# Four-layer decoder: value products of the last self-attention cut into two column halves, and two loops of TensorE work reordered

**Profiler page.** The page is one execution under the profiler, slowest core; times in us unless marked ns, Lnnn a source line. Parts: engine busy times, 40 slices in busy tenths (PEclk is TensorE's granted clock), DMA queues, the critical chain, the costliest instruction groups (busy, mean ns, idle before and its releaser), DMA issues.

```text
span 1661.9 us, 35781 instructions
## 1 busy us (share of the span) xinstructions
PE 1621.5 (98%) x15298; PEld 1098.9 (66%) x15298; DVE 1114.3 (67%) x1974; ACT 750.1 (45%) x1297; POOL 239.8 (14%) x429
## 2 busy tenths in 40 slices
PE   9999999999998899999999999999999999999998
PEld 5574377777755666654377777764566767777765
DVE  3726889999566753266889999535445289999633
ACT  2223466666313541143366666312444366666411
POOL 0011200000010312011200000010455000000030
PEclk9999999999999999999999999999999999999999
DMA  9302020000040011050020000060300220000010
GB/s 281 85 15 82 1 78 2 2 2 2 15 175 1 2 61 38 1 146 36 1 97 2 2 2 2 2 242 0 64 2 1 115 90 2 2 2 2 2 45 11
DMA packets 35522, 71.10 MB, mean 43 GB/s; under 512 B 25359, under 2 KB 29775, under 8 KB 31433
## 3 DMA queue, kind: packets, MB, share of 16 engines
q1 hardware_dynamic: 35240, 68.71, 12.6%
q10 hardware_dynamic: 126, 0.11, 0.0%
HBM read 68.36 MB, written 0.46 MB: 41 GB/s over the span
## 4 chain that ended last, share of the span: by engine, by line
PE 89%; DVE 6%; ACT 2%; POOL 1%; issue 1%; DMA 0%; DVEq 0%; POOLq 0%; ACTq 0%
PE ps L1124 14%; PE ps L1137 14%; PE ps L1037 13%; PE ps L361 9%; PE ps L1503 9%; PE ps L948 3%; PE ps L2601 3%; PE ps L1152 3%; PE ps L529 2%; PE ps L1963 2%; PE ps L958 1%; POOL arena L1797 1%; PE ps L2628 1%; PE ps L984 1%; PE ps L969 1%
## 5 line engine op out<-in xcount | busy, mean ns | idle before, releaser
L1238 ACT ACTIVATE arena<-ps,softmax_stats 128x1500 f32<-128x1500 f32 x168 | 254.0, 1512 | 195.4 <-DVE softmax_stats L1319 193.4
L1137 PEld LDWEIGHTS ps<-arena,ctx_pos 125*64 125x64 f32 x4608 | 222.3, 137 | 58.4 <-issue 56.8
L1124 PE MATMUL ps<-ident,arena 64*125 64x64 f32 x4032 | 239.6, 271 | 1.9 <-ACT arena L1238 1.6
L1137 PE MATMUL ps<-arena,ctx_pos 125*64 125x128 f32 (+1 forms) x4608 | 240.5, 262 | 0.0
L1124 PEld LDWEIGHTS ps<-ident,arena 64*125 64x125 f32 x4032 | 227.2, 186 | 17.0 <-issue 13.5
L1037 PE MATMUL ps<-ctx_feat,arena 64*128 64x500 f32 x1008 | 233.2, 596 | 0.0
L1245 ACT COPY arena<-ps 125x512 f32<-125x512 f32 x336 | 172.5, 599 | 78.3 <-PE ps L1124 78.3
L1317 DVE TENSOR_REDUCE softmax_stats<-ps 128x1 f32<-128x500 f32 x252 | 170.7, 678 | 51.8 <-PE ps L1037 51.7
L361 PE MATMUL ps<-arena 128*128 128x256 f32 x736 | 175.1, 384 | 5.6 <-DVE arena L726 1.7
L1330 DVE TENSOR_SCALAR arena<-arena,softmax_stats 128x1500 f32<-128x1500 f32 x168 | 168.3, 1002 | 5.9
L1503 PE MATMUL ps<-x_feat,arena 128*128 128x448 f32 (+1 forms) x416 | 166.2, 544 | 1.2 <-DVE arena L1615 1.2
(11 more groups left out here) (324 smaller groups left out, 1920.1 us busy)
## 6 DMA issues: line engine op xcount, KB each, us to landing
ctx_pos<-in_ctx SPq DMA_DIRECT2D x1, 2688.0 KB
arena<-in_L1f_gate SPq DMA_DIRECT2D x1, 2304.0 KB, 13.2
arena<-in_L1f_up SPq DMA_DIRECT2D x1, 2304.0 KB, 17.5
arena<-in_L1f_down SPq DMA_DIRECT2D x1, 2304.0 KB, 7.8
arena<-in_L0a_Wq SPq DMA_DIRECT2D x1, 2048.0 KB, 10.8
arena<-in_L0a_Wc SPq DMA_DIRECT2D x1, 2048.0 KB, 18.8
arena<-in_L0x_Wq SPq DMA_DIRECT2D x1, 2048.0 KB, 10.3
arena<-in_L0x_Wo SPq DMA_DIRECT2D x1, 2048.0 KB, 8.4
```

The source lines that it names most:

```text
L1124: m = nc.tensor.transpose(c.ps[0:LP, turn_bank(i, k, r), n * 64:(n + 1) * 64], probs[i % 2][e][rows, l * LP:(l + 1) * LP], c.ident[rows, r ...
L1137: m = nc.tensor.matmul(y[r * 64:(r + 1) * 64, lo:hi], c.ctx_pos[:, j, l, e, :], pT[i % 2][:, lo // 64:hi // 64, LT * e + l, :], start=(l = ...
L1238: nc.scalar.activation(probs[i % 2][e].rearrange("p (k l) -> p k l", k=3), sc[e], ACT.Exp, bias=low[:, i % 4, e:e + 1], accum_out=total[:, ...
```

**Old kernel.**

| | us |
|---|---|
| median of 3 executions | 1659.71 (1658.98 to 1661.06) |
| the profiled execution | 1663.67 |
| its span | 1661.9 |
| PE busy in the span | 1621.5 (98%) |
| DVE busy | 1114.3 (67%) |
| ACT busy | 750.1 (45%) |
| PE's share of the chain that ended last | 89% |
| granted TensorE clock, mean | 0.994 |

**Reference program.**

```python
# layer 0 self-attention
qk = jnp.einsum('bthd,bshd->bhts', q, k) * scale
a = qk ** DEG
a = jnp.where(causal, a * jnp.exp(gate), 0.0)
norm = jnp.sum(a, axis=-1) + 1e-06
y = jnp.einsum('bhts,bshd->bthd', a, v)
y = y / jnp.transpose(norm, (0, 2, 1))[..., None]
return y.reshape(B, T, H * R * D) @ Wc + bc

# layer 3 self-attention
Q = _lora_proj(h, wq, qA, qB, lora_scale)
K = _lora_proj(h, wk, kA, kB, lora_scale)
V = _lora_proj(h, wv, vA, vB, lora_scale)
...
Q = _apply_rope(Q, cos, sin)
K = _apply_rope(K, cos, sin)
...
# masked softmax of Q K^T, times V, then the output projection, head by head
```

**Modification.** In the last self-attention each value product becomes two matmuls, each of 64 columns of weights, which write the two halves of the partitions of the same PSUM bank. For most heads the projection `out` stands ahead of `scores`; for the last two scores it stays behind. In the last rounds `turn` moves behind `scores` and `out`. In the first self-attention the value product of the last key head (`weigh`) moves ahead of the projection `out` of the key head before it.

```diff
@@ first self-attention
             if g + 1 < GH:
                 scores(g + 1)
+            if g == GH:
+                weigh(g - 1)
             if g >= 2:
                 out(g - 2)
-            if 1 <= g <= GH:
+            if 1 <= g < GH:
                 weigh(g - 1)
             if g < GH:
                 spread(g)
@@ last self-attention, context
             for g in range(4):
                 for r in range(2):
-                    m = nc.tensor.matmul(c.ps[:, 6 + r, g * T:(g + 1) * T],
-                                         v[r * TP:r * TP + T, g, h * HD:(h + 1) * HD],
-                                         pT[h % 2][r * TP:r * TP + T, g // 2, (g % 2) * TP:(g % 2) * TP + T],
-                                         start=True, stop=True)
+                    for e in range(2):
+                        m = nc.tensor.matmul(c.ps[e * 64:(e + 1) * 64, 6 + r, g * T:(g + 1) * T],
+                                             v[r * TP:r * TP + T, g, h * HD + e * 64:h * HD + (e + 1) * 64],
+                                             pT[h % 2][r * TP:r * TP + T, g // 2, (g % 2) * TP:(g % 2) * TP + T],
+                                             start=True, stop=True)
             m.then_inc(*y_mm.next())
@@ last self-attention, the loop
-            if 2 <= h <= NH + 1:
+            if 2 <= h < NH:
                 turn(h - 2)
-            if 1 <= h <= NH:
+            if NH - 1 <= h <= NH:
                 scores(h - 1)
             if h >= 3:
                 out(h - 3)
+            if 1 <= h < NH - 1:
+                scores(h - 1)
+            if NH <= h <= NH + 1:
+                turn(h - 2)
             if 2 <= h <= NH + 1:
                 context(h - 2)
```

**Estimate beforehand.** The prediction took TensorE to bound the kernel in both loops. Its terms, 6 + 0.5 + 1.2 = 7.7 us, with the split discounted a little, gave 1652.8 us, range 1649.3 to 1659.0.

**Effect.** Run time stayed within half a per cent, down by 0.4%.

| | before | after |
|---|---|---|
| median, us | 1661.06 (1658.98 to 1662.97, 5 runs) | 1654.00 (1651.28 to 1655.36, 5 runs) |
| ratio to before | | 0.996, 95% interval 0.9944 to 0.9976 |
| span of the profiled execution, us | 1661.9 | 1652.2 |

The kernel is 7.06 us faster by the medians, 6.6 us by the ratio (0.004 x 1661). The two spans differ by 9.7 us, and that is more than the change: from the end of the first self-attention's stage to the start of the last one, where the instructions are the same, the one execution took 4.7 us less than the other.

A forecast was written before the change was run, and what follows sets the result against it.

The forecast's parts named there:

- TensorE bounds the loop, so a shorter burst comes off the end in each round: Last self-attention: what a round's PE work shrinks by comes off the end, 0.38 us a head, 6 us over 16 heads.
- The quadrants work beside each other: Split value products, last self-attention: quadrants load beside each other, a head costs about 0.65 us instead of 1.03 us; likely.
- the rival: Value products: quadrants do not load beside each other, a head costs 1.22 us, kernel 1661.5 us; chances 0.19 same, 0.05 slower.
- Projection ahead of scores saves one change of tile shape per round, at most 1 us in all: Rounds of the last self-attention: the new order removes no wait, only a tile shape change; 0.5 us in the sum.
- No wait stands in the rounds: Last self-attention: rounds follow each other without a gap on PE, other engines idle for a good part of each 7 us.
- The end of the first self-attention gives 1.2 us: Last projection's wait of 1.26 us for VectorE's division goes, as the last value product comes 3.7 us earlier; 1.2 us less.
- The end of the last self-attention comes out at zero: The 1.18 us wait before the transpose goes, waits for ScalarE's copy come, about 0.5 us twice, 0.69 us stays; counted zero.

**Why the prediction was right, and where it missed.**

The forecast was 1652.8 us, 6.9 us below the 1659.71 us known then, from 7.7 us of gain with a small discount; measured were 1654.0 us, a ratio of 0.996 (0.9944 to 0.9976), 6.6 us less. The main cause is the split of the value products in the last self-attention. With it alone the kernel ran at 0.9957 (0.9941 to 0.9972) of before, as fast as with everything.

Below, the loop of the last self-attention is cut in two: its rounds, from the second group of queries and keys to the end of the last one, and its tail, from there to the end of the last projection. These times are of one profiled execution each.

- **TensorE bounds the loop, so a shorter burst comes off the end in each round.** Held in the rounds. The burst of value products fell from 1.03 to 0.61 us, 0.42 us less, and with the split alone the round went from 6.99 to 6.57 us, the same 0.42 us. The forecast had 0.38 us, by the pace of the second layer's tiles of 32 rows (18 ns an instruction); the split products take 0.61/32 = 19 ns. It counted 16 bursts. Thirteen of them lie in the rounds and gave 5.4 us; the gain of the three in the tail went into longer waits and a slower clock, since with the split alone the tail took 16.19 instead of 15.37 us.
- **The quadrants work beside each other.** Held, and shown by the order alone: the same 32 instructions took 0.62 us when four quadrants took turns, 0.9 us with two, 1.44 us when each quadrant got four products in a row. So the rival, that quadrants do not load beside each other and the kernel gets no faster, falls. The Trainium skill, page "TensorEngine Tiling (Array Packing)", section "Key Properties", says that different tiles can load weights and multiply in parallel; these three times agree.
- **Projection ahead of scores saves one change of tile shape per round, at most 1 us in all.** Mis-sized: the forecast took 0.5 us. With the new order alone a round was 0.19 us shorter, and the twelve rounds with that order gave 2.3 us. Half of the 0.19 us is the transpose, 0.22 us ahead of the projection and 0.31 us ahead of the scores; the other half is the projection, 1.83 us ahead of the scores and 1.93 us ahead of the value products. The same section of the skill says that a change of tiling mode drains TensorE. A round with three changes instead of four being shorter agrees with that, but not each change shows a cost: the projection takes 1.83 us whether the scores, in another mode, or a transpose, in its own, come next.
- **No wait stands in the rounds.** The forecast put none there after the change, and this missed. In the changed kernel four rounds of twelve take 6.55 instead of 6.38 us, with the transpose waiting for VectorE, and all rounds together give 7.0 us where the split and the order alone give 5.4 + 2.3. Later scores leave the softmax less time, and each of the four follows a step of VectorE that took 1.35 us beside an operation of GpSimd; in the kernel before it took 0.6 us in nearly every round.
- **The end of the first self-attention gives 1.2 us.** Right mechanism, a little more: the wait of 1.26 us before the last projection went, and the stretch took 10.5 instead of 12.0 us, in the changed kernel and with this part alone.
- **The end of the last self-attention comes out at zero.** This step failed. It weighed the wait of 1.18 us that goes against two waits of 0.5 us that come; they came (0.46 us each), and 0.71 us before a projection stood there twice instead of 0.32 and 0.69 us. But the scores of the last head, no longer behind that wait, met one of their own, 1.72 us for GpSimd's rotation, which the forecast had not followed. And a projection behind it ran at half clock, 3.3 instead of 1.8 us. In the profiles the tail took 17.47 instead of 15.37 us. About 1.6 us of these 2.1 us are the clock: with two idle matmuls in place of the wait the tail took 15.8 us at full clock.

So the profiles show 7.0 us won in the rounds, 2.1 us given back at the end and 1.5 us won in the first self-attention: 6.4 us, beside 6.6 us by the ratio. That the forecast came so near is partly luck: the rounds gave more than the 6.5 us counted for the whole loop, and the tail took 2.1 us back that were not counted at all. That the profiles' 6.4 us agree with the ratio is partly luck too, since the tail differs from one execution to the next. In another execution the old instructions of this tail took 17.01 us, with half clock too. Taken like with like the loop is 6.5 us shorter: 98.36 + 17.01 against 91.36 + 17.47 us, both with the half clock, or 98.36 + 15.37 against 91.39 + 15.82 us, both without, the latter with the idle matmuls added. With the first loop's 1.5 us that makes 8.0 us, inside the interval of 4.0 to 9.3 us.

Open stays how often the tail meets the half clock in either kernel. Without the added matmuls it was met in six profiled executions of seven (the one free of it is that of the kernel before), behind waits of 0.7 to 2.2 us; the one execution with TensorE kept busy had none. That points to the idle time, and one execution does not settle it, the less as waits of 0.71 us stood in it too. Which engine the tail waits for depends on the order of the last rounds: with the transposes ahead of the scores at the end, as before, and all else changed, the wait was 2.19 us for VectorE, and the tail took 18.14 us.

**What to carry to other kernels.**

Where narrow matmuls with few rows and 128 columns of weights take a time that hardly depends on the moving columns (here 64 ns an instruction with 56 of them in the last self-attention, 61 ns with 112 in the first), cut the columns of weights in two so that all four quadrants of the array take turns, and keep them in turn: here it was 1.03 us uncut, and 0.62 us in turn or 1.44 us not in turn for the same products cut. When such a loop gets shorter, follow each helper engine to the last round anew, since there is no further work to hide behind. A rotation on GpSimd that no matmul waited for at 7 us a round held the last scores for 1.7 us at 6.4; with the new order alone, at 6.8 us a round, it was 0.72 us. And where a change is worth 0.1% of a kernel, as the first loop's 1.5 us here, read it from its own stretch of the trace: the unchanged part between the two loops alone moved by 4.7 us between two executions.

**What the runs showed of the hardware that was not expected.**

- The same instructions with the same wait of 1.18 us before them were granted the full clock in one execution and half of it in another, 15.37 against 17.01 us for the stretch.
- A step of VectorE over 128x224 elements, SBUF to SBUF, that takes 0.39 us took 1.26 us in the tail when GpSimd's 1.13 us operation ran at the same time, in the changed kernel and in the one with the transposes ahead of the scores at the end. In the second it lengthened the wait of the tail. The Trainium skill, page "SBUF — State Buffer", section "SBUF: two separate sides", says that an operation of VectorE with two SBUF inputs and one of GpSimd that reads SBUF share a pair of ports under an exclusive lock, held for the whole instruction by the one that starts first. The trace agrees: GpSimd started 0.11 us earlier in both kernels (1270.87 against 1270.98 us in the second) and VectorE ended 0.24 us after it. The same is seen in the rounds: there a step of the same size takes 0.6 us before the change and 0.39, 0.95 or 1.35 us after it, and those above 0.39 us end 0.24 to 0.25 us after GpSimd's operation. It was not tested by itself.
- In one quadrant with four products in a row an instruction takes 45 ns (1.44/32), with two quadrants in turn 28 ns, with four in turn 19 ns. The pace does not double with each doubling of the quadrants.
